# A two-layer transformer kernel: each half carries its own four batches through both parts

## The chip, the cores and the metric

The kernel runs on one core of a Trainium2 chip. The metric is the time of one execution in microseconds, as the device reports it; of several runs the median is taken.

## The reference

The input is x of shape (8, 512, 128): eight batches of 512 tokens. Each batch passes through two layers that are built alike, and no batch needs another one.

```python
x = x + 0.5 * ffn0(layernorm(x))                  # low rank: x U1 V1 + b1, gelu, U2 V2 + b2
x = x + attn0(layernorm(x))                       # 16 heads of 8, causal softmax, layernorm, Wo
x = x + 0.5 * ffn0(layernorm(x))
x = x + 0.5 * moe(layernorm(x))                   # shared part, 8 experts, gates of the best two
x = x + attn1(layernorm(x))                       # 16 heads, weights 1 + s + s*s/2 (Taylor), causal
x = x + 0.5 * moe(layernorm(x))
```

The first three steps are called the attention part here, the last three the Taylor part. In attn1 the squared score is made by ScalarE as a square, then GpSimd masks it and turns it into the Taylor weight.

## The kernel before

SBUF has two big regions, `left` and `right`, and each of the two goes with four of the eight PSUM banks. One region holds one batch at a time, either in the attention part or in the Taylor part, so that two batches are in work at any time. Streams are named by part and half: A1 and A2 are attention on the left and on the right, B1 and B2 the Taylor part on the left and on the right.

One batch of the attention part is the list `ORDER_A`, one of the Taylor part is `ORDER_B`. A step of them, such as `max 12`, is a call of a function of that name on each engine that has one. The steps that matter here: `stat` (mean and variance, VectorE and GpSimd), `centre` (VectorE), `norm` and `split` (transposes on TensorE and their copies), `low`, `up0`, `down0` (the low-rank network), `qkv0`, `pad0` (masked copies of the keys, VectorE), `max` (40 score tiles of 128 x 512, whose maxima VectorE takes in L998), `shift` (the maxima go back as an extra row by a DMA), `exp` (the same 40 tiles again, through ScalarE's exponential, L805), `pv0`, `turn`, `out0`. In the Taylor part: `router`, `gate`, `route`, `expert` (experts 0 to 7 are the first mixture, 8 to 15 the second), `qk1`, `v1`, `pad1`, `sq` (40 tiles, five for each of eight head pairs, L849 on ScalarE and L719 and L739 on GpSimd), `den` and `num` (products of a pair with the weights), `recip`, `scale`, `out1`.

Attention of all batches but one runs on the left (A1, seven batches), the Taylor part of all but one on the right (B2, seven). A2 takes the second batch first, B1 the last batch last. A finished attention batch is handed over through the tiles `mid_next` and `mid_after`, from which the step `take` copies it (L1041, L1043).

Each engine takes its instructions in the order of its program. The table `LOOP` has a string of L and R for each engine: which half's next step stands next. It is written out for the whole kernel, section "all". Nothing is decided at run time; a semaphore wait in front of an instruction holds up all that stand behind it on that engine. Where a product waits for its input, TensorE may first carry out `warm`: products of the identity with itself (L1173) into the bank that is filled next, whose results are written over. `WARM` says before which steps and how many.

## Time and profile before

| | us |
|---|---|
| median of 3 runs | 1472.24 |
| lowest, highest | 1469.65, 1478.45 |
| the profiled execution's own time | 1475.7 |
| its span in the trace | 1474.0 |

The profiled execution is one more run: 1.7 us of its time lie outside of the span that the trace shows, and it is 3.5 us above the median. Its mean granted TensorE clock is 0.953 of full speed. In the rows further down, L is a line of the kernel before, "idle before" is the time in which the engine stood still ahead of an instruction, and x is a count.

### The profile page before, as it was taken

How to read it: one execution, taken by the hardware profiler on the slowest of the kernel's cores; microseconds unless marked ns; L12 is line 12 of the kernel's file. 1: busy time of each engine (PE TensorE's matmuls, PEld its weight loads, DVE VectorE, ACT ScalarE, POOL GpSimd, SP SyncE). 2: the span in 40 equal slices, each digit the busy share in tenths (PEclk: the TensorE clock that was granted, in tenths of full speed). 3: DMA queues.
4: the chain of work that ended last, by engine and by line, in shares of the span. 5: the costliest groups of instructions: out<-in, count | busy, mean ns of one | idle time of the engine just before them, and what ended most of it. 6: DMA issues, size and time to landing. Idle time of an engine off the chain costs nothing. (4 is left out here: it accounts for less than half of the span.)

```text
span 1474.0 us, 27223 instructions
## 1 busy us (share of the span) xinstructions
PE 1260.9 (86%) x10352; PEld 733.0 (50%) x10352; DVE 950.3 (64%) x2923; ACT 724.7 (49%) x1245; POOL 420.0 (28%) x707
## 2 busy tenths in 40 slices
PE   5598778988788887998789987888888988889998
PEld 3254454446544465444554445544555434653456
DVE  6986487446983479634896448863488645874267
ACT  3166436644366444664346543565434654456543
POOL 1023102640026400263003630035300362016730
PEclk9799899999999999999999999899998999999999
DMA  3100001000010000100101000010010100011000
GB/s 118 43 2 1 8 22 44 1 8 16 8 52 1 8 22 9 44 1 8 29 2 45 1 8 23 4 48 1 8 30 1 44 2 1 1 51 44 2 1 15
DMA packets 37203, 28.78 MB, mean 20 GB/s; under 512 B 7960, under 2 KB 36304, under 8 KB 37072
## 3 DMA queue, kind: packets, MB, share of 16 engines
q1 hardware_dynamic: 37072, 27.04, 6.8%
q8 instruction: 82, 1.34, 0.4%
q14 instruction: 49, 0.40, 0.1%
HBM read 5.90 MB, written 2.10 MB: 5 GB/s over the span
## 5 line engine op out<-in xcount | busy, mean ns | idle before, releaser
L998 DVE TENSOR_REDUCE left<-bank 128x4 f32<-128x512 f32 x280 | 184.5, 682 | 28.5 <-PE bank L1262 26.7
L849 ACT ACTIVATE right<-bank 128x512 f32<-128x512 f32 x280 | 158.4, 596 | 89.0 <-PE bank L1372 80.3
L805 ACT ACTIVATE left<-bank 128x512 f32<-128x512 f32 x280 | 160.1, 598 | 82.8 <-PE bank L1283 81.3
L719 POOL TENSOR_SCALAR_AFFINE_SELECT left<-left 128x512 f32<-128x512 f32 (+1 forms) x144 | 82.8, 591 | 338.8 <-ACT left L805 303.3
L1196 PE MATMUL bank<-right,pairs 128*128 128x512 f16 x588 | 161.9, 398 | 11.9 <-DVE right L1077 5.8
L739 POOL TENSOR_SCALAR right<-right 128x1024 f32<-128x1024 f32 x168 | 153.0, 911 | 14.7
L1260 PE MATMUL bank<-left 128*128 128x512 f16 (+1 forms) x448 | 120.8, 319 | 34.5 <-DVE left L998 19.6
L719 POOL TENSOR_SCALAR_AFFINE_SELECT right<-right 128x256 f32<-128x256 f32 (+1 forms) x240 | 99.6, 427 | 161.0 <-ACT right L849 150.9
L1098 DVE SCALAR_TENSOR_TENSOR right<-bank,right 128x128 f32<-128x128 f32 x448 | 125.8, 342 | 11.8 <-PE bank L1348 6.9
L1398 PE MATMUL bank<-right 128*32 128x256 f32 (+3 forms) x1792 | 133.1, 435 | 0.0
L1348 PE MATMUL bank<-ew,right 128*128 128x128 f32 x896 | 120.5, 278 | 8.8 <-DVE right L1087 6.2
L1348 PEld LDWEIGHTS bank<-ew,right 128*128 128x128 f32 x896 | 114.1, 191 | 27.6 <-DVE right L1087 12.9
L1283 PE MATMUL bank<-left 128*128 128x512 f16 (+1 forms) x448 | 104.8, 307 | 23.5 <-DVE left L998 17.9
L824 ACT ACTIVATE right<-bank 128x512 f32<-128x512 f32 x112 | 66.1, 597 | 108.9 <-PE bank L1196 108.1
L710 POOL TENSOR_TENSOR right<-right,epsilon 128x4 f32<-128x4 f32 x25 | 5.4, 215 | 376.8 <-DVE right L912 376.8
L1372 PE MATMUL bank<-right 96*128 96x512 f16 x448 | 99.9, 307 | 4.3 <-ACT right L849 3.0
L1262 PE MATMUL bank<-negmask,identb 128*128 128x128 bf16 x512 | 100.1, 229 | 0.0
L1196 PEld LDWEIGHTS bank<-right,pairs 128*128 128x128 f16 x588 | 53.3, 102 | 74.2 <-DVE right L1108 12.4
L1398 PEld LDWEIGHTS bank<-right 128*32 128x32 f32 x1792 | 53.9, 109 | 64.8 <-issue 61.3
L1260 PEld LDWEIGHTS bank<-left 128*128 128x128 f16 x448 | 45.6, 102 | 76.2 <-DVE left L998 25.1
L1385 PE MATMUL bank<-right,column 128*32 128x256 f32 (+3 forms) x896 | 75.8, 448 | 1.2 <-POOL right L739 1.1
L1015 DVE COPY left<-bank 128x512 f32<-128x512 f32 x28 | 19.3, 689 | 84.4 <-PE bank L1294 84.4
(276 smaller groups left out, 2254.6 us busy)
## 6 DMA issues: line engine op xcount, KB each, us to landing
right<-right SPq DMA_DIRECT2D x168, 64.0 KB, 2.0
left<-left SPq DMA_DIRECT2D x168, 32.0 KB, 1.8
left<-x_dram SPq DMA_DIRECT2D x7, 256.0 KB, 2.8
out_dram<-right SPq DMA_DIRECT2D x7, 256.0 KB, 2.3
left<-left SPq DMA_DIRECT2D x24, 64.0 KB, 2.0
right<-right SPq DMA_DIRECT2D x24, 32.0 KB, 1.9
wo<-wo_dram SPq DMA_DIRECT2D x1, 512.0 KB, 3.6
ew<-ew_dram SPq DMA_DIRECT2D x1, 512.0 KB, 4.7
```

The lines of the kernel that those rows point to most:

```text
L719: return pool.affine_select(out=v, in_=v, compare_op=ALU.is_ge, fill=fill, base=0, pattern=[[0, heads], [1, P]], channel_multiplier=-1)
L739: pool.tensor_scalar(v, v, 1.0, 1.0, ALU.mult, ALU.add).then_inc(h.masked1, 1)
L805: act.activation(h.probs[:, g % 2, u * S:(u + 1) * S], ps[:, :], ACT.Exp).then_inc(h.act, 1)
L849: act.activation(h.wts[:, p % 2, u * S:(u + 1) * S], ps[:, :], ACT.Square, bias=1.0, scale=FEAT ** -0.5).then_inc(h.act, 1)
L998: dve.tensor_reduce(h.bmax[:, u * NT:(u + 1) * NT], ps[:, :].rearrange("p (b k) -> p b k", k=P), AX.X, ALU.max).then_inc(h.dve, 1)
L1098: last = dve.scalar_tensor_tensor(out=dst[:, t, :], in0=ps[:, t * P:(t + 1) * P], scalar=h.comb[:, t, e:e + 1], in1=h.acc[:, t, :], op0=AL ...
L1196: done = mm(out, left, right, start=first, stop=last)
L1260: mm(ps[:, c0:c0 + n_keys], h.q0a[:, g, qt * P:(qt + 1) * P], h.kpad0[:, g * GH + j, 0:n_keys], start=True, stop=False)
L1262: last = mm(ps[:, c0 + n_keys - P:c0 + n_keys], identb[:, :], negmask[:, :], start=False, stop=True)
L1283: last = mm(ps[:, c0:c0 + WIDTH[kt]], h.kpad0[:, g * GH + j, kt * P:(kt + 1) * P], h.q0a[:, g, kt * P:S], start=True, stop=True)
L1348: last = mm(ps[:, t * P:(t + 1) * P], h.hexp[:, e % 2, t * P:(t + 1) * P], ew2[:, e, :], start=True, stop=True)
L1398: last = mm(h.num[HD1 * j + c:HD1 * j + c + 32, kt * P:S], h.v1[:, kt, hd * HD1 + c:hd * HD1 + c + 32], h.wts[:, p % 2, c0:c0 + WIDTH[kt]] ...
```

## The change

The two halves are made alike. The left takes batches 0, 2, 4, 6 and the right 1, 3, 5, 7, and each takes its batch through `ORDER_A` and then through `ORDER_B` in place: both parts use the same tile x, so that `take`, `mid_next` and `mid_after` are gone. The right half stands behind the left: it begins its first batch when the left is at `exp 13` of its own. The tables have three sections: "begin" (the left alone, up to `exp 12`), "body" (rest of the left's batch, a whole batch of the right, start of the left's next), repeated three times with the same strings, and "finish". The next x of a half is loaded by `fetch` as soon as `expert 8` has read the old one.

```diff
-CUT = ORDER_A.index("max 4")
-FRONT, BACK = ORDER_A[:CUT], ORDER_A[CUT:]
...
-SECTIONS = {"all": {
-    "L": (listing(("A1", 0, ORDER_A), ("A1", 1, FRONT)) + turns_of(listing(("A1", 1, BACK), ("A1", 2, FRONT)))
-          + listing(("A1", B - 2, BACK), ("B1", 0, ORDER_B))),
-    "R": (listing(("A2", 0, ORDER_A)) + turns_of(listing(("B2", 0, ORDER_B)))
-          + listing(("B2", B - 3, ORDER_B), ("B2", B - 2, ORDER_B))),
-}}
-
-WARM = {
-    ("A1", 0, "up0 1"): 6, ("A2", 0, "down0 0"): 8, ("A1", 0, "low 1"): 6, ("A2", 0, "out0"): 4,
...
+BATCH = [("A", step) for step in ORDER_A] + [("B", step) for step in ORDER_B]
+LEFT_CUT, RIGHT_CUT = BATCH.index(("A", "exp 13")), BATCH.index(("A", "stat 0"))
+TURNS = B // 2 - 1
...
+    n = len(BATCH)
+    return {
+        "begin": {"L": span("1", 0, left, 0), "R": span("2", 0, right, 0)},
+        "body": {"L": span("1", left, n, 0) + span("1", 0, left, 1), "R": span("2", right, n, 0) + span("2", 0, right, 1)},
+        "finish": {"L": span("1", left, n, TURNS), "R": span("2", right, n, TURNS)},
+    }
...
+            steps(fns, 0, "begin", engine, enter)
+            for i in range(TURNS):
+                steps(fns, i, "body", engine, enter)
+            steps(fns, 0, "finish", engine, enter)
...
+            def fetch(h, it, _n, step):
+                if isinstance(it, int) and it == TURNS:
+                    return
+                sp.wait_ge(h.moe_added, (it * 2 + 1) * (NE + 1) + 1)
+                load(h.partner, it + 1)
...
+                if h in (A1, A2) and k == 0:
+                    pool.memset(h.vaug[:, :, :, HD0:HD0 + 1], 1.0).then_inc(h.ones_laid, 1)
...
             def norm(h, it, k, step):
 
+                passed.wait_ge(h.ln_ready, it * h.lns + k + 1)
                 ps = fill(passed, h, it, step, "lnT")
-                warm(h, it, step, ps)
-                passed.wait_ge(h.ln_ready, it * h.lns + k + 1)
```

The last hunk stands for some ten like it: the identity products are gone, and the wait for a step's input stands ahead of the wait for its bank. Smaller edits: the padded keys of both parts share one place in a region (`kpads`), the result tile `res` has a place of its own, and GpSimd lays the ones in `vaug` anew for each batch.

What it does to the order, at three places. The first is VectorE where the left takes maxima of score tiles in the first half of a batch (TENSOR_REDUCE with `bank`, 128x4). Before, the right is in its experts at that time (SCALAR_TENSOR_TENSOR 128x128):

```order
L1087 SCALAR_TENSOR_TENSOR right<-bank,right 128x512
L1098 SCALAR_TENSOR_TENSOR right<-bank,right 128x128 x4
L998 TENSOR_REDUCE left<-bank 128x4
L1098 SCALAR_TENSOR_TENSOR right<-bank,right 128x128 x8
L998 TENSOR_REDUCE left<-bank 128x4
L1098 SCALAR_TENSOR_TENSOR right<-bank,right 128x128 x8
L998 TENSOR_REDUCE left<-bank 128x4
L1098 SCALAR_TENSOR_TENSOR right<-bank,right 128x128 x8
L998 TENSOR_REDUCE left<-bank 128x4
L1098 SCALAR_TENSOR_TENSOR right<-bank,right 128x128 x4
```

After, the right half is in the middle of its Taylor attention there, and needs VectorE for `scale` (TENSOR_TENSOR 128x512) and `out1` alone:

```order
L952 MEMSET left 32x256
L954 TENSOR_SCALAR left<-left,headmask 96x512 x4
L1089 TENSOR_TENSOR right<-bank,right 128x512
L962 TENSOR_REDUCE left<-bank 128x4 x3
L952 MEMSET left 32x256
L954 TENSOR_SCALAR left<-left,headmask 96x512 x4
L962 TENSOR_REDUCE left<-bank 128x4 x4
L952 MEMSET left 32x256
L954 TENSOR_SCALAR left<-left,headmask 96x512 x4
L1095 TENSOR_TENSOR right<-bank,right 128x512
```

So the maxima, which stood among the right's expert sums, stand among the right's `scale` steps now, beside pads and masks of the left itself.

The second place is TensorE at the end of the program. Before, the last experts of both halves alternate (`ew,left` is B1, `ew,right` is B2):

```order
L1348 MATMUL bank<-ew,left 128x128 x4
L1181 MATMUL bank<-ident,right 128x128 x4
L1196 MATMUL bank<-left,pairs 128x512 x3
L1348 MATMUL bank<-ew,left 128x128 x4
L1196 MATMUL bank<-pairs,right 128x8 x12
L1196 MATMUL bank<-right,pairs 128x512 x12
L1196 MATMUL bank<-left,pairs 128x512 x3
L1348 MATMUL bank<-ew,left 128x128 x4
L1196 MATMUL bank<-right,pairs 128x512 x6
```

After, there are rows of the right alone at the end, here from `num`, `scale` and `out1` on to its second mixture:

```order
L1336 MATMUL bank<-right 32x128 x4
L1336 MATMUL bank<-right 32x256 x4
L1345 MATMUL bank<-right,spread 128x512 x4
L1354 MATMUL bank<-wo,right 128x128 x16
L1129 MATMUL bank<-ident,right 128x128 x4
L1144 MATMUL bank<-pairs,right 128x8 x12
L1144 MATMUL bank<-right,pairs 128x512 x18
L1278 MATMUL bank<-sw,right 128x128 x8
L1286 MATMUL bank<-ew,right 128x128 x4
L1144 MATMUL bank<-right,pairs 128x512 x3
L1286 MATMUL bank<-ew,right 128x128 x4
```

All 28 `sq` tiles from `sq 12` on and what follows them are without a partner.

The third place is ScalarE where one half runs its network or its mixture. ACT_TABLE_LOAD fetches the table of another function (L780 gelu of the network, L809 sigmoid, L824 gelu of the experts). Before:

```order
L774 ACTIVATE left<-bank 128x512
L765 ACTIVATE right<-bank 128x512
L809 ACT_TABLE_LOAD
L809 ACTIVATE right<-bank 128x32
L815 ACTIVATE right<-bank 128x512
L761 ACTIVATE left<-bank 128x512
L815 ACTIVATE right<-bank 128x512
L786 ACTIVATE left<-bank 128x512
L788 ACTIVATE left<-bank 128x512
L791 ACTIVATE left<-bank 128x64x8
L824 ACT_TABLE_LOAD
L824 ACTIVATE right<-bank 128x512 x8
```

After (L755 gelu of the network, L780 exponential, L784 and L790 sigmoid, L799 gelu of the experts):

```order
L780 ACTIVATE right<-bank 128x512 x2
L784 ACT_TABLE_LOAD
L784 ACTIVATE left<-bank 128x32
L790 ACTIVATE left<-bank 128x512
L771 ACTIVATE right<-bank 4x512
L790 ACTIVATE left<-bank 128x512
L780 ACT_TABLE_LOAD
L780 ACTIVATE right<-bank 128x512 x2
L799 ACT_TABLE_LOAD
L799 ACTIVATE left<-bank 128x512 x8
L780 ACT_TABLE_LOAD
L780 ACTIVATE right<-bank 128x512 x6
```

The other half is in its exponentials now, and the tables alternate with theirs. Over the whole program ScalarE has 57 such loads before and 72 after.

## Rows read from the trace of the kernel before

**Rows 1.** The page: busy time, and the span in 40 slices.
```profile
PE 1260.9 (86%) x10352; PEld 733.0 (50%) x10352; DVE 950.3 (64%) x2923; ACT 724.7 (49%) x1245; POOL 420.0 (28%) x707
PE   5598778988788887998789987888888988889998
```

**Rows 2.** Busy times in three stretches of the span.
```profile
core 0: us, PE busy (x) PEld busy (x) DVE busy (x) ACT busy (x) POOL busy (x), PEclk, DMA share, GB/s
15.00:181.00 166.00, 131.97 (x990) 74.48 (x990) 117.53 (x309) 78.54 (x138) 29.84 (x48) 0.92 0.08 26
181.00:1228.00 1047.00, 901.97 (x7388) 520.59 (x7390) 669.44 (x2058) 528.40 (x904) 306.11 (x503) 0.95 0.07 17
1228.00:1474.00 246.00, 223.35 (x1968) 134.46 (x1960) 153.86 (x521) 116.05 (x200) 80.74 (x133) 1.00 0.07 17
```

**Rows 3.** The same view in three shorter stretches.
```profile
541.00:601.00 60.00, 48.59 (x323) 33.44 (x324) 51.96 (x177) 24.84 (x38) 3.48 (x6) 0.91 0.05 15
601.00:651.00 50.00, 48.13 (x475) 23.48 (x477) 22.95 (x58) 36.04 (x68) 25.90 (x44) 1.00 0.13 33
1340.00:1400.00 60.00, 58.42 (x639) 26.98 (x632) 21.57 (x42) 35.80 (x68) 45.97 (x76) 1.00 0.06 14
```

**Rows 4.** Timeline of one attention batch on the left (start us, us, what).
```profile
505.25 0.87 DVE L909 BATCH_NORM_STATS2 left<-left 128x6 f32<-128x128 f32 x4 [2.85 <-DMA left<-x_dram]
...
608.03 1.15 ACT L805 ACTIVATE left<-bank 128x512 f32<-128x512 f32 x2 [1.72 <-PE bank L1283]
...
682.41 0.69 DVE L949 SCALAR_TENSOR_TENSOR mid_after<-bank,left 128x512 f32<-128x512 f32 x1 [4.24 <-PE bank L1232]
...
685.90 0.87 DVE L909 BATCH_NORM_STATS2 left<-left 128x6 f32<-128x128 f32 x4 [2.79 <-DMA left<-x_dram]
```

**Rows 5.** Timeline of one Taylor batch on the right.
```profile
555.43 0.87 DVE L909 BATCH_NORM_STATS2 right<-right 128x6 f32<-128x128 f32 x4
...
631.61 1.05 ACT L849 ACTIVATE right<-bank 128x512 f32<-128x512 f32 x2
...
684.10 1.09 ACT L849 ACTIVATE right<-bank 128x512 f32<-128x512 f32 x2 [0.94 <-PE bank L1372]
...
701.29 0.87 DVE L909 BATCH_NORM_STATS2 right<-right 128x6 f32<-128x128 f32 x4
...
736.61 0.86 DVE L909 BATCH_NORM_STATS2 right<-right 128x6 f32<-128x128 f32 x4
```

**Rows 6.** Timeline of the start on VectorE.
```profile
48.46 1.87 DVE L998 TENSOR_REDUCE left<-bank 128x4 f32<-128x512 f32 x3
...
59.45 0.68 DVE L998 TENSOR_REDUCE left<-bank 128x4 f32<-128x512 f32 x1
```

**Rows 7.** Groups of instructions by line; operations, busy us, mean ns, idle before.
```profile
L998 DVE TENSOR_REDUCE left<-bank 128x4 f32<-128x512 f32 x280 | 184.5, 682 | 28.5 <-PE bank L1262 26.7
L1173 PE MATMUL bank<-ident 128*128 128x128 f32 x288 | 40.7, 294 | 0.5 <-ACT left L780 0.4
L1114 DVE TENSOR_SCALAR right<-right,pairmask 96x512 f16<-96x512 f16 x112 | 43.7, 451 | 17.1 <-DMA right<-right 16.7
L824 ACT ACT_TABLE_LOAD x19 | 24.4, 1283 | 0.7 <-PE bank L1348 0.4
L1114 DVE TENSOR_SCALAR left<-left,pairmask 96x512 f16<-96x512 f16 x16 | 4.5, 342 | 1.4 <-DMA left<-left 1.4
L1043 DVE COPY mid_next<-mid_after 128x512 f32<-128x512 f32 x6 | 2.6, 427 | 0.2
```

**Rows 8.** Busy times of ScalarE's squares alone (L849), and their count.
```profile
1340.00:1400.00 60.00, 27.43 (x52) 1.00 0.06 14
```

**Rows 9.** Timeline of the last Taylor batch, on the right.
```profile
1365.26 0.60 ACT L849 ACTIVATE right<-bank 128x512 f32<-128x512 f32 x1 [0.40 <-PE bank L1372]
...
1423.61 1.20 ACT L849 ACTIVATE right<-bank 128x512 f32<-128x512 f32 x2
...
1443.04 0.87 DVE L909 BATCH_NORM_STATS2 right<-right 128x6 f32<-128x128 f32 x4
```

More of the change, by code:

```diff
@@ L60 @@
 CHAIN_ROUTE = 13
-REGION = 21500
+REGION = 21928
 W_SCALE = 64.0
@@ L156, with span, sections @@
-WARM = {
[7 rows of a table removed]
-}
+    expert.8 fetch expert.9-15 store""")
+BATCH = [("A", step) for step in ORDER_A] + [("B", step) for step in ORDER_B]
+LEFT_CUT, RIGHT_CUT = BATCH.index(("A", "exp 13")), BATCH.index(("A", "stat 0"))
+TURNS = B // 2 - 1
+def span(side, first, last, turn):
+    return [(kind + side, turn, step) for kind, step in BATCH[first:last]]
+def sections(left, right):
+    n = len(BATCH)
[4 more added lines that the diff above has]
+    }
@@ L577, in build_program, with steps @@
         QK_DMAS = 6
-        def steps(fns, it, section, engine):
+        def steps(fns, it, section, engine, enter=None):
+            for name, turn, step in [part[0] for part in SECTIONS[section].values() if part and enter]:
+                enter(streams[name], it + turn, step)
             for side, (name, turn, step) in weave(section, engine):
@@ L994, in rowmax @@
                 g, u = divmod(n, NU0)
-                if step == BACK[0]:
-                    h.chain.start(it, chained(FRONT))
                 ps = full(passed, h, it, step, "s")
@@ L1168, in _ @@
             passed.wait_ge(setup, SETUP)
-            def warm(h, it, step, ps):
-                for _ in range(WARM.get((h.name, it, step), 0)):
-                    mm(ps[:, 0:P], ident[:, :], ident[:, :], start=True, stop=True)
             def norm(h, it, k, step):
+                passed.wait_ge(h.ln_ready, it * h.lns + k + 1)
                 ps = fill(passed, h, it, step, "lnT")
-                warm(h, it, step, ps)
-                passed.wait_ge(h.ln_ready, it * h.lns + k + 1)
                 for t in range(NT):
```

321 lines of the change are left out of this document (131 added, 190 removed), and 6 rows, old and new, of the table WARM.

## The prediction

> **What bounds the kernel now.** I read the page first. TensorE is busy for 86% of the span, VectorE for 64%, and after the first two no slice of the forty has TensorE idle for long [rows 1]. The page's chain of waits covers only the last 2 us and says nothing here. Next come the busy times in three stretches, which the program's own structure cuts [rows 2]: until 181 us two attention batches run beside each other (TensorE 132 us of 166 busy, VectorE 118); until 1228 us attention on the left runs beside the Taylor part on the right (902 of 1047, so 86%); after that two Taylor batches run beside each other (223 of 246, 91%). Within the middle stretch the limit changes: at 541 to 601 us, where the left's maxima fall together with the right's experts, VectorE is busy for 52 us of 60; at 601 to 651 us, where the left's exponentials fall together with the right's squares, TensorE is for 48 of 50 [rows 3]. So the kernel has two chains of work that share two engines, and the change alters only which piece of one chain lies beside which piece of the other, and what is alone at the ends.
>
> **Prices from the trace.** The timelines give the lengths [rows 4, 5]. A turn of the left, from one batch's first statistics to the next one's, is 685.90 - 505.25 = 180.7 us. The attention batch in it reaches `exp 13` after 102.8 us (608.03); from there to its end it takes 74.4 us (682.41), and 3.5 us go to the next start. The Taylor batch beside it takes 181.2 us (555.43 to 736.61): 145.9 for the first mixture and its attention (to 701.29), 35.3 for the second mixture. Its `sq 12` is at about 632, since that row holds `sq 11` and `sq 12`; so 105 us of it lie behind `sq 12`. A pair of one attention and one Taylor batch thus costs 181 us when mixed. Unmixed it costs: two attention batches 166 us less the weights' preparation (12 us, before the maxima begin at 48.46 [rows 6]) and less most of the 22 us in which the next batch has begun, so some 140 to 152 us, 70 to 76 each; two Taylor batches and the last mixture of a third 246 us, some 115 each. That is 185 to 191 us for a pair: mixing whole parts gains 2 to 5%, no more.
>
> **The change, part by part.**
> 1. The start. The left is alone up to `exp 12`. Its first maximum stands at 48.46 and is set by loads, the network's chain and the weights' preparation, which stay. Its tenth ends at 60.1, without a row of the right between them [rows 6]. Then come 17 more maxima at 0.682 us, 11.6 us [rows 7], and the chain from the tenth through `shift` and its DMA to the exponentials, some 5 us before they start and 13 of them at about 1 us. I take 78 us for the beginning of the body. Bounds: 74 (maxima alone, 60.1 + 11.6 + a little) and 93 (where the trace, with the right beside it, has `exp 13`).
> 2. The body, three times. In it each half takes one batch through both parts, one after the other. At the mixed prices that is 181 + 181 = 362 us. By pieces: the left's attention behind `exp 13` beside the right's up to there (one batch at 70 to 76 us), 0.9 of a Taylor batch unmixed (about 103), and the rest, one attention batch and 1.1 Taylor batches, mixed (181 + 12): 366 to 372. For a lower price speaks that the right's squares now lie beside the left's maxima, which was not so before. I take 362, between both.
> 3. The last turn. It is a body without the 103 us in which the left's next attention would have run beside the right's last 105 us, and these are done by the right alone.
> 4. The tail alone. 28 squares from `sq 12` on are 5.6 pairs. From 1340 to 1400 us ScalarE made 52 squares, 10.4 pairs [rows 8], in 58.4 us of TensorE that hold some other products [rows 3], so TensorE needs at most 5.6 us for one. GpSimd is busy for 45.97 / 10.4 = 4.4 us for one [rows 3]. So 25 to 31 us; I take 28. From the last square to the second mixture's first statistics it takes 14 us (16 and 19 with company [rows 5, 9]), and the mixture itself 31 (1443.04 to the end [rows 9]). Together 73 us. With company it took 109 us from 1365.26.
> 5. Handing over goes: two copies of 0.43 us each on VectorE per turn [rows 7], and the wait for the next x, 2.8 us in each of six turns, since `fetch` comes earlier [rows 4]. Bounds 0 and 17 + 5 us. It helps only where the left's attention is what ends last.
> 6. Fifteen more table loads at 1.283 us [rows 7], between the exponentials of one half and the gelus of the other: 0 to 19 us. ScalarE is busy for 49%, so I take a third, 6 us, and the same for item 5 as a gain. They cancel.
> 7. The identity products, 288 records with 40.7 us busy [rows 7], stand ahead of waits. Their own time costs nothing and gains at most 5 us. What they leave is item 8. The exchange of the two waits' order, the ones on GpSimd (eight short operations on an engine busy for 28%) and `kpads` cost nothing: the same operation starts after both waits in either order.
> 8. The clock. The granted clock is 0.95 in the mixed stretch and 0.92 in the one with two attention batches, and 1.00 with two Taylor batches [rows 2]. At two levels, full and half, 0.95 means that a tenth of the time is at 1.2 GHz, where the products take twice as long: some 18 us of each turn. It falls where TensorE waits for a chain or for VectorE, as in 541 to 601 (0.91) [rows 3]. Without identity products it may fall more often there: bounds 0 and 5 us a batch.
>
> On item 8 the Trainium skill, page "TensorE: Matmul & The Clock Gate" (section "What's actually happening"), says that the throttled state is the default and that activity releases it. By that rule taking filler products away speaks against this change. The trace shows that the clock falls in spite of them, so it does not show what they give.
>
> Another row speaks against it: a pad of the Taylor part takes 451 ns on the right, where GpSimd masks for the left meanwhile, and 342 ns on the left at the end [rows 7]. The change brings the attention's 16 pads beside the Taylor part's masks: at most 16 x 0.11 = 1.7 us per batch, inside the range of the body. The Trainium skill, page "SBUF — State Buffer" (section "SBUF: two separate sides"), has a port pair that VectorE and GpSimd lock against each other; the rows agree with it, and it changes no term.
>
> **The sum.** 78 + 3 x 362 + (362 - 103) + 73 = 1496 us of span. The profiled execution had 1.7 us outside of the span and was 3.5 above the median, so 1496 + 1.7 - 3.5 = 1494 us, 1.5% slower. In short the span is 4 x body + 48, and it equals today's 1474 when the body is 356.5 us.
>
> **Rivals.**
> - Better company (faster). The pieces that press on VectorE (27 maxima, pads) lie beside the pieces that press on TensorE (squares, `den`, `num`) in both halves, instead of maxima beside experts. For it: the two limits in turn [rows 3], and 91% of TensorE where the Taylor parts ran together [rows 2]. A body has 2 x 156 = 312 us of TensorE busy at the mixed rate (902 / 1047 x 181); at 91% this is 342 us, and 4 x 342 + 48 = 1416, a time of 1414. Against it: before, the offset between the halves could be chosen as well. It decides from a body under 356.5 us. Chance 0.26.
> - Worse company. Two chains of attention lie beside each other in each body, where TensorE's clock was 0.92, one string serves all three turns, table loads and lower clock count in full: 372 + 3 = 375 a body, 1548 of span, 1546. For it: the unmixed prices; against it: the left's exponentials give the right's chain something to hide behind. Chance 0.20.
> - Nothing comes of it: what the body gains, the lonely ends take, with a body of 354 to 359 us; 1464 to 1484. Chance 0.12.
> - My forecast, body 359 to 367 us, 1482 to 1515: 0.42.
>
> A measurement of this kernel tells about 1% from no change, so 1457.5 to 1487 is "same": the third rival, a little of the forecast's lower part and of the first rival, 0.20. Faster: 0.27. Slower: 0.53. The range 1420 to 1550 leaves out half of the first rival and the upper end of the second, the unmixed price with both bounds of items 1 and 6.
>
> **What would show it.** The body begins at 78 us (first statistics of the right in the window behind the start). The left's first statistics of successive batches are 362 us apart. TensorE is busy for about 86% in a body, for half or less before 78 us, and for three quarters in the last 73 us. The first rival is right if the distance is below 356 and the maxima lie in windows in which TensorE is over 85% busy. The second is right if the granted clock in the body is clearly below 0.95, or if ScalarE's loads stand in the waits of TensorE. I am wrong altogether if one half waits for the other's step in TensorE's fixed order for tens of us in each body, since no price here holds that.

## The result: 3.5% slower, where 1.5% was forecast

| | us |
|---|---|
| kernel before, median of 4 runs | 1474.58 (1469.65 to 1478.45) |
| changed kernel, median of 4 runs | 1523.98 (1521.53 to 1533.96) |
| ratio, with its 95% interval | 1.0346 (1.0308 to 1.0385) |
| profiled execution after: own time, span | 1521.53, 1518.8 |
| its mean granted TensorE clock | 0.944 (before 0.953) |

The page of the changed kernel, the same two lines as [rows 1], and the clock's:

```profile
PE 1254.3 (83%) x10064; PEld 699.1 (46%) x10064; DVE 965.0 (64%) x2909; ACT 748.3 (49%) x1260; POOL 421.7 (28%) x713
PE   4677988988887888988988787889888777888986
PEclk9798998999999999999999899999999798998998
```

TensorE does much the same work, but its share falls from 86 to 83%. In the middle of the span the digits are no worse than before; those below 8 gather in the first four slices, in the 32nd to 34th (1177 to 1291 us, in the last turn), and the last slice is a 6, where it was an 8 before.

Busy times by the program's own sections (begin; three bodies; the last turn in three pieces; the tail from `sq 12` on), which answers to [rows 2]:

```profile
0.00:77.50 77.50, 42.39 (x208) 22.38 (x208) 49.77 (x115) 20.63 (x34) 5.87 (x26) 0.87 0.23 67
77.50:436.00 358.50, 306.53 (x2513) 171.81 (x2514) 237.90 (x720) 186.74 (x315) 105.34 (x175) 0.96 0.07 17
436.00:794.60 358.60, 306.89 (x2515) 171.74 (x2514) 237.62 (x721) 186.55 (x314) 105.33 (x175) 0.96 0.07 17
794.60:1153.00 358.40, 305.43 (x2516) 171.09 (x2515) 237.75 (x722) 186.71 (x314) 105.28 (x175) 0.96 0.07 17
1153.00:1347.00 194.00, 152.22 (x1169) 79.60 (x1167) 112.70 (x329) 101.48 (x172) 53.93 (x89) 0.90 0.06 15
1347.00:1416.00 69.00, 59.67 (x453) 37.82 (x452) 48.33 (x178) 26.98 (x44) 12.13 (x20) 0.93 0.08 19
1416.00:1432.00 16.00, 14.99 (x121) 8.52 (x120) 5.50 (x16) 10.52 (x20) 7.18 (x12) 1.00 0.10 22
1432.00:1518.80 86.80, 66.21 (x586) 36.16 (x584) 35.39 (x113) 28.64 (x50) 26.65 (x44) 0.92 0.02 7
```

The columns are those of [rows 2]: sum, then busy us of TensorE, its weight load, VectorE, ScalarE and GpSimd, and the granted clock. A body keeps TensorE busy for 306.5 of 358.5 us (85.5%), as a turn did before. The lower shares are at the ends: 55% in the start, 78% in the first 194 us of the last turn, 76% in the tail.

The timeline of the right half, on VectorE and ScalarE, gives the marks that answer to [rows 4, 5, 9]:

```profile
77.91 0.86 DVE L879 BATCH_NORM_STATS2 right<-right 128x6 f32<-128x128 f32 x4
...
436.62 0.86 DVE L879 BATCH_NORM_STATS2 right<-right 128x6 f32<-128x128 f32 x4
...
1153.51 0.86 DVE L879 BATCH_NORM_STATS2 right<-right 128x6 f32<-128x128 f32 x4
...
1430.97 1.73 ACT L822 ACTIVATE right<-bank 128x512 f32<-128x512 f32 x3
...
1487.53 0.87 DVE L879 BATCH_NORM_STATS2 right<-right 128x6 f32<-128x128 f32 x4
```

They are the first statistics of the right's batches (77.91, 436.62, 1153.51), `sq 12` of its last batch (the third of the three squares from 1430.97, at about 1432.1), and its second mixture (1487.53). Set beside the sum of the prediction:

| piece | forecast | measured | difference |
|---|---|---|---|
| begin | 78 | 77.9 | 0 |
| three bodies | 3 x 362 = 1086 | 1153.5 - 77.9 = 1075.6 | -10.4 |
| last turn up to `sq 12` | 259 | 1432.1 - 1153.5 = 278.6 | +19.6 |
| tail | 73 | 1518.8 - 1432.1 = 86.7 | +13.7 |
| span | 1496 | 1518.8 | +22.8 |

The forecast time was 1494 and the measured one is 1524. The 7 us that the table does not hold come from the step from a span to a median: the profiled execution had 2.7 us outside of its span and lay 2.5 below the median, so that 5.2 us are added, where the forecast added 1.7 and took off 3.5.

Against the kernel before the same spans say where the time went. Two more rows of its timeline, the left's first statistics in the third and the seventh batch:

```profile
324.44 0.68 DVE L909 BATCH_NORM_STATS2 left<-left 128x6 f32<-128x128 f32 x3 [2.71 <-DMA left<-x_dram]
...
1051.01 0.87 DVE L909 BATCH_NORM_STATS2 left<-left 128x6 f32<-128x128 f32 x4 [2.69 <-DMA left<-x_dram]
```

Four turns take 726.6 us, 181.6 for a pair of one attention and one Taylor part. The changed body holds two such pairs in 358.5, 179.3 each. Eight pairs are 1453 us before and 1434 after, so 21 and 85 us are left. Call these the ends: all that the span has beyond eight mixed pairs, the last turn's surplus with it. **By this split the pairs gained 19 us and the ends lost 64.** All that follows is about those ends, about the identity products, and about what makes a body good.

### The profile page after: what moved, and what is told of

Same layout as the page of the kernel before. It is cut to its first block and busy times, and to the rows that moved or that the text cites. A ratio compares the mean times of both kernels' runs of the same rounds, so it can differ in the third digit from the quotient of the medians.

```text
span 1518.8 us, 26638 instructions
## 1 busy us (share of the span) xinstructions
PE 1254.3 (83%) x10064; PEld 699.1 (46%) x10064; DVE 965.0 (64%) x2909; ACT 748.3 (49%) x1260; POOL 421.7 (28%) x713
## 5 line engine op out<-in xcount | busy, mean ns | idle before, releaser
L694 POOL TENSOR_SCALAR_AFFINE_SELECT left<-left 128x256 f32<-128x256 f32 (+1 forms) x192 | 90.5, 487 | 317.8 <-ACT left L780 195.2
L962 DVE TENSOR_REDUCE left<-bank 128x4 f32<-128x512 f32 x160 | 104.1, 682 | 33.3 <-PE bank L1202 32.6
L962 DVE TENSOR_REDUCE right<-bank 128x4 f32<-128x512 f32 x160 | 104.0, 681 | 25.0 <-PE bank L1202 24.4
L780 ACT ACTIVATE right<-bank 128x512 f32<-128x512 f32 x160 | 90.1, 601 | 50.8 <-PE bank L1221 50.4
L780 ACT ACTIVATE left<-bank 128x512 f32<-128x512 f32 x160 | 89.5, 600 | 51.9 <-PE bank L1221 51.1
L1144 PE MATMUL bank<-left,pairs 128*128 128x512 f16 x336 | 88.0, 385 | 8.6 <-DVE left L1026 5.2
L714 POOL TENSOR_SCALAR left<-left 128x1024 f32<-128x1024 f32 (+1 forms) x96 | 87.1, 908 | 8.4
L714 POOL TENSOR_SCALAR right<-right 128x1024 f32<-128x1024 f32 (+1 forms) x96 | 87.1, 908 | 8.4
L1200 PE MATMUL bank<-right 128*128 128x512 f16 (+3 forms) x256 | 71.2, 323 | 16.4 <-ACT right L780 7.3
L1047 DVE SCALAR_TENSOR_TENSOR left<-bank,left 128x128 f32<-128x128 f32 x256 | 72.0, 344 | 17.4 <-PE bank L1286 13.9
L1336 PE MATMUL bank<-right 128*32 128x512 f32 (+3 forms) x1024 | 75.7, 435 | 0.0
L1336 PE MATMUL bank<-left 128*32 128x512 f32 (+3 forms) x1024 | 75.5, 435 | 0.0
L799 ACT ACTIVATE right<-bank 128x512 f32<-128x512 f32 x64 | 37.9, 597 | 67.9 <-PE bank L1144 67.6
```

What stands on the lines that cost most here:

```text
L694: return pool.affine_select(out=v, in_=v, compare_op=ALU.is_ge, fill=fill, base=0, pattern=[[0, heads], [1, P]], channel_multiplier=-1)
L714: pool.tensor_scalar(v, v, 1.0, 1.0, ALU.mult, ALU.add).then_inc(h.masked1, 1)
L780: act.activation(h.probs[:, g % 2, u * S:(u + 1) * S], ps[:, :], ACT.Exp).then_inc(h.act, 1)
L962: dve.tensor_reduce(h.bmax[:, u * NT:(u + 1) * NT], ps[:, :].rearrange("p (b k) -> p b k", k=P), AX.X, ALU.max).then_inc(h.dve, 1)
L1047: last = dve.scalar_tensor_tensor(out=dst[:, t, :], in0=ps[:, t * P:(t + 1) * P], scalar=h.comb[:, t, e:e + 1], in1=h.acc[:, t, :], op0=AL ...
L1144: done = mm(out, left, right, start=first, stop=last)
```

## The experiments

Each kernel is compared with the kernel before on its own chip, whose medians were 1468 to 1473 us. "Body" is the distance of the right's first statistics in successive batches.

| kernel | median us | ratio (95%) | span | clock |
|---|---|---|---|---|
| last turn in the body's order | 1505.22 | 1.0241 (1.0212 to 1.0270) | 1508.5 | 0.947 |
| the same, identity products at the ends | 1503.64 | 1.0186 (1.0152 to 1.0221) | 1505.5 | 0.951 |
| the same, 347 identity products | 1493.05 | 1.0174 (1.0153 to 1.0195) | 1490.4 | 0.975 |
| the same, 485 identity products | 1490.82 | 1.0124 (1.0099 to 1.0149) | 1489.4 | 0.990 |
| changed, one ScalarE table | 1516.96 | 1.0307 (1.0274 to 1.0341) | 1518.9 | 0.940 |
| before, one ScalarE table | 1468.25 | 0.9984 (0.9962 to 1.0005) | 1472.3 | 0.942 |
| before, no identity products | 1484.84 | 1.0097 (1.0070 to 1.0123) | 1482.9 | 0.924 |
| the same, waits as in the changed kernel | 1484.43 | 1.0109 (1.0084 to 1.0133) | 1486.1 | 0.918 |
| before, 370 identity products | 1459.12 | 0.9894 (0.9868 to 0.9921) | 1458.9 | 0.970 |
| before, 405 identity products | 1458.55 | 0.9900 (0.9879 to 0.9921) | 1458.4 | 0.976 |
| no offset, plain string | 1720.46 | 1.1714 (1.1691 to 1.1736) | 1718.4 | 0.871 |
| offset of 12 steps, plain string | 1703.51 | 1.1604 (1.1580 to 1.1627) | 1701.3 | 0.891 |
| offset at `exp 13`, plain string | 1862.92 | 1.2644 (1.2606 to 1.2682) | 1859.3 | 0.863 |
| offset of a whole part, plain string | 1789.05 | 1.2153 (1.2116 to 1.2190) | 1786.6 | 0.867 |

**The last turn's own order.** The changed kernel has strings of its own for "finish". Here they are made from those of the body: the left's steps that no longer exist are struck out.

```diff
+def ended_by_body():
+    keep = len(SECTIONS["finish"]["L"])
+    for engine, table in LOOP["body"].items():
+        out, seen = [], 0
+        for side in "".join(table.split()):
+            seen += side == "L"
+            if side == "R" or seen <= keep:
+                out.append(side)
+        LOOP["finish"][engine] = "".join(out)
```

> The changed kernel, with one thing undone of its tables: the last section ("finish") takes its order from the string of the body, without the steps of the left's next attention. In the changed kernel the right half needs 278.6 us from its first statistics to sq 12 in the last section, and 256.7 in the body before it. Theory A (the last section's own string is the worse order): the right reaches sq 12 some 20 us sooner, and the span falls by 15 to 22 us, from 1518.8 to about 1500. Theory B (the last turn is slow because nothing of a next attention fills it, and TensorE's clock falls): the time stays within 4 us, whatever the string.

The ratio fell from 1.0346 to 1.0241, by 1.0% or 15 us. Windows of this kernel over its last turn and tail:

```profile
1160.50:1421.00 260.50, 220.26 (x1732) 123.04 (x1740) 168.97 (x528) 139.37 (x236) 73.58 (x122) 0.94 0.07 17
1421.00:1508.50 87.50, 65.96 (x581) 37.45 (x576) 34.29 (x109) 28.41 (x49) 26.22 (x43) 0.92 0.02 7
```

and of the changed kernel over the same pieces:

```profile
1153.50:1432.00 278.50, 226.51 (x1733) 125.80 (x1734) 166.03 (x522) 138.56 (x235) 72.77 (x120) 0.91 0.07 16
```

The same products, some 1730 records, take 260.5 us in place of 278.5. TensorE is busy for 6 us less, at a clock of 0.94 in place of 0.91, and idle for 12 us less. The right's attention part in it, which was 193 us long (1153.5 to 1346.9), is 165 us (1160.5 to 1325.3). The left got no further by the old string: it is at its second mixture 231 us into the turn with it and 229 us without. So the old string put the left's steps ahead of the right's and gained nothing by it. The tail is 87.5 us, no shorter than before: hardly a step of the left stands in it that the right's could be ordered against. The first theory holds for the piece. The span fell by only 10.3 us, not by 15 to 22, because the three bodies, whose strings were not touched, took 360.9 us each in this execution, 2.4 more than in the changed kernel's; in the medians it is 15 us.

**The identity products, taken out of the kernel before.**

```diff
-WARM = {
-    ("A1", 0, "up0 1"): 6, ("A2", 0, "down0 0"): 8, ("A1", 0, "low 1"): 6, ("A2", 0, "out0"): 4,
...
-}
+WARM = {}
```

> The kernel before, without identity products (WARM empty), all else kept. If they are worth what the prediction held (at most 5 us in all), it is 0 to 5 us slower than the kernel before. Rival: they hold up TensorE's clock at the chains, and their loss is a good part of the 49 us; then it is 15 us slower or more, and the granted clock falls from 0.95 in the mixed turns.

1.0% slower, some 14 us, just under the 15 of the rival and far over the 5 of the prediction. Windows of the kernel before, and below of the kernel without the products, in three stretches that end at the left's first statistics of its third and its seventh batch (324.4 and 1051.0; without the products 330.9 and 1057.8):

```profile
15.00:324.00 309.00, 255.45 (x2004) 141.46 (x2008) 202.43 (x553) 155.59 (x271) 76.39 (x125) 0.92 0.08 23
324.00:1051.00 727.00, 626.79 (x5132) 365.84 (x5128) 466.46 (x1448) 364.04 (x622) 209.37 (x345) 0.95 0.06 17
1051.00:1474.00 423.00, 375.05 (x3212) 222.24 (x3200) 271.94 (x885) 203.36 (x349) 130.93 (x216) 0.98 0.06 17
```

```profile
15.00:331.00 316.00, 255.51 (x1898) 135.71 (x1904) 202.71 (x554) 155.44 (x271) 76.81 (x126) 0.85 0.08 22
331.00:1058.00 727.00, 616.90 (x5012) 356.04 (x5020) 464.37 (x1449) 363.75 (x622) 208.48 (x345) 0.93 0.06 17
1058.00:1482.00 424.00, 368.35 (x3130) 216.00 (x3132) 272.42 (x885) 203.35 (x349) 130.38 (x215) 0.97 0.06 17
```

The clock falls most in the first stretch, from 0.92 to 0.85. There TensorE has some 106 records less to do and is busy for just as long (255.5 us), since what is left takes longer. Nearly all of the loss lies there, 7 us; the mixed stretch is as long as before (727 us) at a clock of 0.93 in place of 0.95. So 41 us of filler products [rows 7] bought 9 us of span in this execution, and 14 by the medians.

**The order of the two waits**, in the kernel without the products: the wait for the input ahead of the wait for the bank, at the dozen places where the change has it. One of them:

```diff
             def norm(h, it, k, step):
 
-                ps = fill(passed, h, it, step, "lnT")
-                warm(h, it, step, ps)
                 passed.wait_ge(h.ln_ready, it * h.lns + k + 1)
+                ps = fill(passed, h, it, step, "lnT")
```

> The kernel before without its identity products and with the wait for the input ahead of the wait for the bank, as the changed kernel has it; against the kernel without the identity products alone, whose ratio was 1.010 (1.007 to 1.012). The prediction's item 7 (the exchange of the two waits costs nothing): a ratio of 1.007 to 1.013, so the 14 us are the products' own. Rival (the order of the waits matters, since the copy into the bank is released later): 1.016 or more.

1.0109 against 1.0097 on another chip, with intervals of 0.0025 to either side: no difference that can be told. The exchange costs at most some 5 us in this kernel, and the 14 us are the products' own.

**One table for ScalarE**, in both kernels: they leave out the gelus and the sigmoids, so their values are other ones.

```diff
-                    act.activation(h.hid0[:, f, :], ps[:, :], ACT.Gelu_apprx_tanh, bias=b1[:, f:f + 1],
+                    act.activation(h.hid0[:, f, :], ps[:, :], ACT.Identity, bias=b1[:, f:f + 1],
...
-                    act.activation(h.hexp[:, e % 2, :], ps[:, :], ACT.Gelu, scale=1 / W_SCALE)\
+                    act.activation(h.hexp[:, e % 2, :], ps[:, :], ACT.Identity, scale=1 / W_SCALE)\
```

> The changed kernel with Identity in place of both gelus and the sigmoid on ScalarE, so that the values of the networks, gates and experts are other ones: 1 table load in place of 72. Each load lasts 1.28 us, 91 us in all. If loads hide beside other work, it gains little, below 20 us. Rival: they stand in the chains between TensorE and ScalarE, and it gains 40 us or more. What counts is the difference to the same edit of the kernel before: below 6 us by the prediction, 15 to 20 if the 15 added loads are paid in full.

> The kernel before with the same edit (Identity in place of both gelus and the sigmoid, other values, 1 table load in place of 57). The prediction: it gains at most 6 us less than the changed kernel does by it. Rival: 15 to 20 us less.

The changed kernel gains 0.4% by it (1.0346 to 1.0307, intervals that overlap, and spans of 1518.8 and 1518.9), the one before 0.2%. The fifteen loads more are thus worth 0.2% or 3 us, and even that is within the uncertainty. That is the prediction's side (below 6 us) and not the rival's (15 to 20). In the changed kernel's row for the loads ahead of the exponentials, 23 of the 71 listed, there are 0.4 us of idle time ahead of the loads in all: they begin right behind the work before them. That they then hide in a wait of ScalarE for TensorE fits the two times, but no row here shows it.

```profile
L780 ACT ACT_TABLE_LOAD x23 | 29.5, 1283 | 0.4
```

**Identity products put back**, into the changed kernel with the mended last turn. Each group stands ahead of a step of TensorE whose wait was over 0.9 us in the trace of the kernel that it was put into; the bank is taken first, then the products, then the wait for the input.

```diff
+WARM = {('A1', 0, 'down0 0'): 4,
+ ('A1', 0, 'norm 1'): 16,
...
+ ('B2', 3, 'split 2'): 16}
...
-                passed.wait_ge(h.ln_ready, it * h.lns + k + 1)
                 ps = fill(passed, h, it, step, "lnT")
+                warm(h, it, step, ps)
+                passed.wait_ge(h.ln_ready, it * h.lns + k + 1)
```

> The kernel with the last turn in the order of a body (1508.5 us of span), and 347 identity products of TensorE put back ahead of 55 steps whose wait was over 0.9 us in its trace (norms, low, up0, down0, shift, split); nothing is left out. Theory (the identity products are worth in the new arrangement what their removal cost in the old one, about 14 us, since the granted clock of the ends rises from 0.87 and 0.92): 8 to 18 us faster than the kernel without them, a time of 1487 to 1497 us, and a ratio to the kernel before of 1.011 to 1.018. Rival (their gain was tied to the old order; here they collide with products that are ready sooner): no gain or slower, 1505 us or more, granted clock at the start still under 0.9.

1.0241 to 1.0174, as the theory had it, at its lower end. The third of them that lies at the two ends, alone:

> The kernel with the last turn in the order of a body, with identity products at the two ends alone: 107 of the 347, in the left's first attention batch and in the right's last batch. Nothing is left out. If the gain of about 10 us comes from the lonely ends, this keeps 5 us or more of it, a time of 1493 to 1500 and a ratio to the kernel before of 1.017 to 1.021; if it comes from the bodies, at 3 us each, this keeps under 3 us, ratio 1.022 or more.

1.0186 falls on the side of the ends, though the interval (1.0152 to 1.0221) just reaches the other bound. The timeline agrees: against the kernel without products the begin is 1.0 us shorter, the last turn 4.6 (255.7 for 260.3) and the tail 2.0. The bodies take 362.4 on average against 360.9, though only the first of them has any of the products; nothing in the kernel explains that. The changed kernel had 358.5 with the same strings: one execution's body is good to some 2 us each way. Then 138 more products than the 347, above all ahead of `scale`:

> The kernel with the last turn in the order of a body and 485 identity products of TensorE, 138 more than the first version with them: eight ahead of each first scale step of a Taylor attention (scale 0 and scale 4, whose wait was 1.5 to 3 us) and ten elsewhere. Nothing is left out. If what remains of the loss is the clock, this closes more of it: a ratio to the kernel before of 1.007 to 1.013. If what remains is the stretches in which one half is alone, it stays at 1.014 or more, since those have waits that no product fills.

1.0124. Its windows (begin, three bodies, last turn, tail):

```profile
0.00:76.10 76.10, 47.73 (x303) 31.63 (x304) 50.08 (x115) 20.94 (x35) 6.10 (x27) 0.91 0.23 68
76.10:434.90 358.80, 321.70 (x2729) 192.99 (x2733) 237.10 (x721) 186.67 (x315) 105.80 (x175) 0.99 0.07 17
434.90:792.00 357.10, 320.07 (x2735) 193.13 (x2742) 237.46 (x722) 186.77 (x315) 105.48 (x174) 1.00 0.07 18
792.00:1151.60 359.60, 322.66 (x2733) 194.72 (x2740) 237.80 (x722) 186.78 (x315) 105.36 (x174) 0.99 0.07 17
1151.60:1405.60 254.00, 224.98 (x1868) 133.66 (x1876) 168.42 (x527) 138.94 (x235) 73.21 (x121) 1.00 0.07 18
1405.60:1489.40 83.80, 68.67 (x645) 42.30 (x648) 34.41 (x109) 28.59 (x49) 26.29 (x44) 0.99 0.03 7
```

Against the kernel without products (77.9, 360.9 a body, 260.3, 87.7) the begin is 1.8 us shorter, the bodies 2.4 each, the last turn 6.3 and the tail 3.9. The clock is at its full level nearly throughout, and the body is 358.5, what the changed kernel had at 0.96: a body is bound by more than the clock. The tail at 0.99 still takes 84 us, in which TensorE is busy for 69, the identity products with it, and idle for 15. The ratio lies in the range of the first answer, the clock (1.007 to 1.013), near its upper end; 1.2% and a tail of 84 us remain for the second. Both are partly true.

**The same in the kernel before**, 226 more and then another 35.

> The kernel before with 226 identity products more, 370 in place of 144, ahead of the norms, down0, shift and scale steps whose wait on TensorE was over 0.9 us in its trace. Theory (a higher granted clock in the mixed stretch, now 0.95, shortens it as it did at the start): 3 to 10 us faster than before, ratio 0.993 to 0.998, granted clock 0.96 or more. Rival (in the mixed stretch other engines' chains set the pace, and the clock there is worth next to nothing, as the body of the changed kernel shortened by 3 us at most): ratio 0.998 to 1.002.

> The kernel before with 405 identity products, 35 more than the version with 370, ahead of nine steps that still waited over 0.9 us there. Theory (the 1.1% that the 370 gained is real and nearly all that is to be had): 0.986 to 0.992. Rival (the gain was a matter of that chip): 0.996 or more. Against the new arrangement with its 485 the difference at equal treatment is then what the arrangement itself costs: 1.5 to 2.5% expected.

0.9894 and 0.9900 on two chips: 1.0 to 1.1% faster than the kernel before. That is more than the first theory asked for (0.993 to 0.998) and what the second did; the second helping of 35 gave nothing that can be told. A row of the windows over the mixed stretch of the last of them (before: [rows 2]):

```profile
181.00:1212.00 1031.00, 921.84 (x7763) 554.47 (x7782) 669.20 (x2059) 527.88 (x904) 305.16 (x503) 0.97 0.07 18
```

The work of 181 to 1228 us before is done by 1212: 16 us less for 1047, with a clock of 0.97 in place of 0.95 and 375 records more (7763 against 7388). These two are the only ones here that keep every value and are faster than the kernel before.

The new arrangement with 485 ran on the same chip: 1.0124 against 0.9900, so with fillers on both sides it is 2.3% slower, 32 us by the medians and 31 by the spans. Where these lie, by the timelines (a pair from four turns or three bodies; the ends are the span less eight pairs). Each row is one execution, in which a pair is good to about 1 us and so the split between pairs and ends to about 8:

| | span | a pair | ends |
|---|---|---|---|
| before, no identity products | 1482.9 | (1057.8 - 330.9) / 4 = 181.7 | 29 |
| before, 405 | 1458.4 | (1038.0 - 324.2) / 4 = 178.5 | 31 |
| new, last turn mended, none | 1508.5 | (1160.5 - 77.9) / 6 = 180.4 | 65 |
| new, last turn mended, 485 | 1489.4 | (1151.6 - 76.1) / 6 = 179.3 | 55 |

Without fillers the new arrangement gains 10 us in its pairs and loses 36 at its ends. With them it loses 6 in the pairs too and 25 at the ends: the products gave the old one's pairs more (3.2 us each, against 1.2) and the new one's ends (65 to 55, where the old one's stayed near 30). What is gained or lost in the pairs is of the size that one execution is good for; the loss at the ends is well above it.

**The offset between the halves, with plain strings.** Four kernels in which the engines take steps in the order R L R L throughout the body, with the left ahead by nothing, by 12 steps, by the change's offset, or by a whole attention part (`LEFT_CUT` 0, 12, the index of `exp 13`, and that of the Taylor part's `stat 0`; the diff shows the first). Nothing is left out in any of them.

```diff
-LEFT_CUT, RIGHT_CUT = BATCH.index(("A", "exp 13")), BATCH.index(("A", "stat 0"))
+LEFT_CUT, RIGHT_CUT = 0, 0
...
+    for engine in LOOP["body"]:
+        LOOP["begin"][engine] = "L" * lag
+        LOOP["body"][engine] = "RL" * n
+        LOOP["finish"][engine] = "RL" * (n - lag) + "R" * lag
```

> The changed kernel with the halves without an offset: both begin at the start, and right and left take their steps in turn, so that attention lies beside attention and the Taylor part beside the Taylor part, four times; there are no stretches in which one half is alone. By the prediction's unmixed price, 185 to 191 us for a pair, four pairs and the ends make 1495 to 1545 us. Theory (what the change loses is the lonely ends, and what the offset gains in the body is about 14 us): this comes out at 1500 to 1530, near the changed kernel. Rival 1 (company of equal parts is much worse, TensorE waiting while both halves take maxima): over 1560. Rival 2 (the offset gains nothing at all, so lonely ends are pure loss): under 1480.

> As the kernel without an offset, but the right half is 12 steps behind the left, so about 12 lonely steps stand at each end, and one chain's statistics and norms lie beside the other's products. Theory (an offset that keeps two chains from waiting together pays more than its lonely steps cost): 5 to 30 us faster than with no offset. Rival (lonely steps cost what they hold and nothing is gained): 5 to 15 us slower than with no offset.

> The changed kernel's sections, with the body begun at exp 13 as there, but each engine's string of the body is plain R L R L for every step, and the finish alternates until the left runs out. Nothing is left out. With no offset and the same plain string a pair took 427 us, with the written strings at this offset 358.5. Theory 1 (the gain is the company: what lies beside what): a body of 360 to 385 us, a time of 1540 to 1620. Theory 2 (the gain is the written strings, the offset alone gives little): a body over 405 us, a time over 1700.

> As the kernel with plain strings, but the body begins where the left is at the first statistics of its Taylor part, so the Taylor part of one half lies beside the attention of the other throughout, the pairing of the kernel before; the left is alone for a whole attention part, the right at the end for a whole Taylor part. Theory 1 (parts that differ are the best company, whatever the strings): a body 10 us or more below that of the offset at exp 13, and ends longer by 20 to 60 us. Theory 2 (the two offsets are alike in company, as the prediction's unmixed and mixed prices, 2 to 5% apart, would have it): bodies within 10 us of each other, and the whole slower by its longer ends.

The theory of near equal prices fell at once: with no offset it is 1720 us, where 1500 to 1530 were expected and over 1560 for the first rival. An offset of 12 steps gained 17 us on it, as expected. At the change's own offset the theory of company (360 to 385 a body) fell to that of the strings (over 405). With a whole part of offset the body is 27 us below that at `exp 13`, as its first theory had it, but no better than with no offset at all, and the rest of the span is only some 10 us longer, not 20 to 60 (505 us beside three bodies, against 495). So it does not show that parts that differ are the best company. Windows over one body of each, in this order:

```profile
437.00:864.00 427.00, 317.28 (x2508) 181.15 (x2512) 228.28 (x723) 170.19 (x303) 104.32 (x175) 0.87 0.06 15
```

```profile
461.00:880.00 419.00, 323.56 (x2508) 181.68 (x2513) 233.09 (x722) 190.46 (x317) 105.00 (x174) 0.88 0.06 15
```

```profile
530.00:985.00 455.00, 337.54 (x2516) 184.06 (x2513) 239.64 (x724) 210.51 (x332) 106.54 (x174) 0.86 0.05 14
```

```profile
560.00:987.00 427.00, 327.13 (x2512) 181.16 (x2512) 229.36 (x721) 197.85 (x323) 104.76 (x174) 0.87 0.06 15
```

427, 419, 454 and 427 us (distances of first statistics), for the same two batches that the written strings do in 358.5. The change's own offset is the worst of the four with a plain string and is 96 us better with the written one. With plain strings the offset moves a body by 35 us (419 to 454), and the strings at one offset move it by 96: how the steps are interleaved, step by step, weighs more than what lies beside what. Whether another offset, with strings written for it, would beat 358.5 was not tried.

The clock goes down with the plain strings, 0.86 to 0.88 in place of 0.96. Of the 96 us at the change's offset, 31 are TensorE busy for longer with the same products (337.5 against 306.5) and the rest is more idle time. The largest part of that idle time is ahead of the transposes of `norm` and `split`, where TensorE waits for the input that VectorE centres. These rows give the us, the number of waits and the longest over one body, first for the plain string at `exp 13`, then for the changed kernel:

```profile
PE bank L1141 <- DVE left L902: 25.0, 7, 4.5
PE bank L1141 <- DVE right L902: 22.6, 7, 4.3
```

```profile
PE bank L1129 <- DVE left L890: 7.2, 5, 3.9
PE bank L1129 <- DVE right L890: 4.1, 4, 1.7
```

47.6 us against 11.3; it is 33.6 with no offset, 32.5 with 12 steps and 40.0 with a whole part.

## Why the prediction was right or wrong

The direction was right and the size was not: 22 us were forecast and 49 measured. The time of 1524 lies outside of the forecast's own 1482 to 1515, between it and the 1546 of the second rival. Two terms of the sum failed, the last turn and the tail, and one was put at nothing that is worth 14 us, the identity products.

**Item 1, the start, and item 2, the body: right.** 77.9 for 78, and 358.5 for 362. The break-even for the span was put at 356.5, and the body of 358.5 is above it. Taken strictly it is half a microsecond under the forecast's own 359 to 367 and in the range of the third rival (354 to 359, nothing comes of it). That rival's time of 1464 to 1484 was missed by 40 us all the same, since its ends were those of the forecast. The first rival (a body of 342) was wrong: TensorE is at 85.5% in the body, not 91. The second came nearer in time than the forecast (22 us off against 30) but was wrong in its place: 375 a body is not what was seen, the cost lies behind the bodies. The kernels with plain strings show that the price of 362 had a weaker basis than the text gave it. It took the mixed price of the kernel before as a property of the parts; it is one of well written strings. It came out because the new strings are as good as the old. Nothing in the prediction asked for that, so this much was luck: an arrangement with plain strings would have been missed by 57 to 92 us a body.

**Item 3, the last turn: the step that failed.** It said "a body without the 103 us". With the body's order that is what it is: 1421 - 1160.5 = 260.5 us, beside 259 forecast. The changed kernel's string for this section is another one, and its price was never asked. With it the piece takes 278.6, which is 18 to 20 us more; the medians confirm 15.

**Item 4, the tail: mis-sized.** 73 was forecast, 86.7 measured. By its own steps: from `sq 12` to the last square 40.8 us, not 28; from there to the second mixture 14.6, for 14 (the 19 us that the prediction read for it with company are 18.2, if counted from the end of the last square as its 16 are); the mixture 31.3, for 31. The first step had only the squares' TensorE time, 5.6 pairs at 5 us. Windows of the changed kernel:

```profile
1432.00:1473.00 41.00, 34.78 (x342) 15.66 (x344) 9.11 (x18) 17.60 (x34) 22.66 (x37) 0.92 0.01 1
1473.00:1487.50 14.50, 10.97 (x116) 6.56 (x108) 6.51 (x14) 1.72 (x4) 2.79 (x5) 1.00 0.00 1
1487.50:1518.80 31.30, 20.46 (x132) 13.95 (x132) 19.77 (x81) 9.33 (x14) 1.21 (x2) 0.88 0.06 17
```

In the first row TensorE is busy for 34.8 us, 6.8 more than the 28 of the forecast, and idle for 6.2. Of the busy time 3.8 us are `out1` and 2.0 `scale`, which stand between the squares in the order and were not counted. The idle time is that of a chain without a partner, in which TensorE stands still while another engine makes its next input. The clock has its part too: with 485 identity products the tail is 3.9 us shorter, 83.8, and so still 11 us over the forecast.

**Items 7 and 8, the identity products and the clock: the other step that failed.** "Their own time costs nothing and gains at most 5 us", with 0 to 5 us a batch for the clock in the range and nothing in the sum. The range held it, the sum did not. Taking them out of the kernel before costs 14 us; putting them back at all long waits gives the new arrangement 1.2% (1.0241 to 1.0124), some 17 us. In the table of pieces this has no row of its own: by the marks of the two kernels, 6.3 us of it are in the last turn, 3.9 in the tail, 1.8 in the begin and 2.4 in each body. The place is where item 8 looked for it, the stretches in which TensorE waits; the size of the start was missed (0.92 to 0.85 in the clock). Of the Trainium skill, page "TensorE: Matmul & The Clock Gate" (section "What's actually happening"), the prediction cited that activity releases the throttled state, and set it aside because the clock fell in spite of the fillers. The runs agree with the page: 0, 144, 370 and 405 products give the kernel before a clock of 0.924, 0.953, 0.970 and 0.976. That the clock fell in spite of 144 of them did not speak against their worth: there were too few.

**Item 5 and item 6** were said to cancel. The tables cost 0.2% at most; the handing over was not tried by itself, so whether they cancel is not shown.

**The sum of causes**, as far as it was shown. 3.5% are 50 us. 1.0% is the last turn's order. About 1% is the identity products, taken from the kernel before. The order of the waits is nothing that can be told, and the tables are at most some 0.2%. What is left is the arrangement: with the last turn mended and no identity products on either side it is 1.0241 / 1.0097 = 1.4%, with many on both sides 2.3%. By the table of pairs and ends it is the ends, of which one half has to take 76 to 78 us at the start and 84 to 88 us in the tail by itself. Why the two figures differ is less sure: the same table puts it on the pairs, which the products shorten by more in the old arrangement, but by no more than its rows are good for. Whether better placed fillers would do as much for the new one stays open. How much the handing over, the late load of x and the pads that stand beside masks are worth stays open too. For the pads the rows say this much. Those of the Taylor part take 442 and 429 ns on both sides, near what the right had alone (451, [rows 7]). Those of the attention part, which the prediction priced, now take 385 and 409 ns. The last row is the kernel before, with 345:

```profile
L1063 DVE TENSOR_SCALAR left<-left,pairmask 96x512 f16<-96x512 f16 x64 | 24.5, 442 | 31.0 <-DMA left<-left 31.0
L1063 DVE TENSOR_SCALAR right<-right,pairmask 96x512 f16<-96x512 f16 x64 | 23.6, 429 | 0.2 <-DMA right<-right 0.2
L954 DVE TENSOR_SCALAR left<-left,headmask 96x512 f16<-96x512 f16 x64 | 20.8, 385 | 0.2
L954 DVE TENSOR_SCALAR right<-right,headmask 96x512 f16<-96x512 f16 x64 | 22.3, 409 | 0.2
L988 DVE TENSOR_SCALAR left<-left,headmask 96x512 f16<-96x512 f16 x112 | 31.9, 345 | 0.4
```

That is 0.04 to 0.06 us a pad, about half of the 0.11 that the prediction had taken for its bound, and at most 1.0 us a batch.

## What to carry to other kernels

An offset between two halves buys company in the middle and pays with a stretch at either end in which one half is alone; price those ends from their chain, with every step that lies in it and its waits, before the middle, since a middle that is already well interleaved may have little left to give (here 19 us against 64). Where a section has an order of its own, price that order too, and try the plain derivation from the order that is known to work. And where TensorE waits for other engines and the granted clock is below its full level, filler products into the bank that is filled next are a cheap try: 226 of them, ahead of waits over 0.9 us, took the kernel before from a clock of 0.953 to 0.970 and made it 1.1% faster; the next 35 gave nothing.

## What was not expected of the hardware

- **The clock pays back more than the fillers cost, even at 86% busy.** The 405 products, 111 us of TensorE in the group below, made the span 24.5 us shorter than with none (1482.9 to 1458.4). TensorE's busy time grew by 46 us only (1244.4 to 1290.1), so the other products, the same in both, took 65 us less at a clock of 0.976 in place of 0.924. A granted clock of 0.95 looked like little, but it was worth 1% of the time, in a kernel in which VectorE is busy for 52 of 60 us in part of each turn [rows 3].

```profile
L1231 PE MATMUL bank<-ident 128*128 128x128 f32 x810 | 111.0, 290 | 6.0 <-DVE left L1056 2.6 <-DVE right L1198 2.1 <-ACT left L838 1.1
```

- **The clock is not the whole.** Bodies took 358.5 and 360.9 us without fillers and 362.4 with some in the first of three, in executions whose mean clock was 0.944 to 0.951; with fillers throughout it is 358.5 at 0.99. The tail went from 87.7 to 83.8 us with the clock from 0.92 to 0.99.
- **A poor order costs clock as well as waits.** A body with a plain string takes 17 to 27% longer with the very same instructions, and a sixth to a third of that is TensorE busy for longer with the same products at a lower clock (0.86 to 0.88 for 0.96), not waiting.
